# A graph-attention kernel on one core: row fetches and row stores shared anew between ScalarE and SyncE, and the turn of the sums moved from ScalarE to VectorE

## The chip, the cores and the metric

The kernel runs on one core of one Trainium2 chip. The metric is the device time of one launch in microseconds (us). TensorE (PE), VectorE (DVE), ScalarE (ACT), GpSimd (POOL) and SyncE (SP) each work through an instruction queue of their own and meet at semaphores; DMAs are issued by SP, ACT and POOL.

## The reference

There are 100000 nodes with 32 features and 25000 edges with a source and a destination node, sorted by destination; every edge has 2 heads of 32 attributes.

```python
h = maximum(layernorm(x), 0)
feat_src = (h @ W2s + b2s).reshape(n, 2, 32)
feat_dst = (h @ W2d + b2d).reshape(n, 2, 32)
en, ev = feat_src[src], feat_dst[dst]
e = sum(leaky_relu(en + ev, 0.2) * attn, -1)         # one score for an edge and head
ee = exp(e - segment_max(e, dst)[dst])
alpha = ee / maximum(segment_sum(ee, dst)[dst], 1e-9)
msg = softmax(en * edge_attr * alpha, -1)
g_sum = segment_sum(msg, dst).sum(heads)
out = x + (h + g_sum) @ W1 + b1
```

Most nodes have no incoming edge: their row is `x + h @ W1 + b1`. The other rows also get the sum over their edges.

## The kernel before

**Nodes.** All 100000 rows pass through in 13 chunks `m`: loaded to `xm`, normalised (VectorE and ScalarE), turned and multiplied by `W1` (TensorE), added, and written to `out` (`node_store`). ScalarE issues the loads from the fourth chunk on and all the stores.

**Edges.** The edges lie in 128 partitions and 196 columns, so one column is 128 edges. For each edge the rows of x of its source and its destination are brought to `ends`. Columns 0 to 63 are the first half, 64 to 195 the second; column 64 (`SHORT_COL`) is real in 40 partitions only. The rows of x come in two ways: POOL gathers a whole column (128 rows) with one indirect DMA on one side; SP and ACT fetch single rows of 128 bytes, one DMA each, whose address they first load into registers, 32 at a time. The source side of the last 7 columns (`SINGLE`) and the rows of the short column are SP's (896 and 80 DMAs), and that of the `FETCHED` columns before them is ACT's. `fetch_some(n)` is ACT's next n fetches, written between its other work.

**The edge loop.** 13 groups `g` of up to 16 columns (`GROUPS`) go through normalisation, products, score and products with the attributes. The first four are the first half (`GA` = 4). A semaphore `s_gather[g]` tells VectorE that POOL's gathers of group g have landed. After the first half comes its softmax, and beside groups 4 to 11 runs the last part of the first half, `third(t)`, in column groups t = 0 to 7 of 8 columns. After the edge loop come the second half's softmax and t = 8 to 18 of 12 columns.

**The last part, one column group.** VectorE forms `z`, ScalarE its exponential (`third_exp`), VectorE normalises it, sums the heads and scans along the columns, so that the last edge of a node holds the sum (`run_of`). The sums are turned from features-by-columns to columns-by-features (`run_t`): that is `third_turn`, on ScalarE. TensorE transposes them, ScalarE copies them to `ut` (`third_rows`), TensorE multiplies by `W1`, and VectorE adds them to `base` (`s_row` counts these). `base` then holds finished rows of `out`.

**The stores of these rows.** They start when all node stores have landed. POOL waits for `s_row` of a column group and stores its columns from `POOL0` = 10 on, one indirect DMA a column, after its last gather. Columns 0 to 5 (`STORED`), 28 rows of column 9 (`SHARED`, the column `SHARED_COL`) and the 40 of the short column are SP's, row by row, after its fetches. Columns 6 to 8 (`ASTORED`) and the other 100 rows of column 9 are ACT's: `store_some(n)` is its next n stores, written among the steps of the last part. The row addresses pass through DRAM to one partition (`store_idx`, which shares its memory with `sqm`).

The order on each engine is the order of the code; nothing reorders it.

Of the kernel before, what the change touches and what calls it, by code (L numbers as in the profile page):

```python
# [5 lines left out]
def gnn_kernel(nc, x, src, dst, edge_attr, W1, b1, W2s, b2s, W2d, b2d, attn, out):  # L6
    fp32, bf16, i32 = mybir.dt.float32, mybir.dt.bfloat16, mybir.dt.int32
    ALU, ACT, AX = mybir.AluOpType, mybir.ActivationFunctionType, mybir.AxisListType
    ds = bass.ds

    N, F = x.shape
# [11 lines left out]
    EP = 128  # L23
# [14 lines left out]

    FETCHED = 2
    FETCHED0 = SINGLE0 - FETCHED  # L40
# [6 lines left out]

    ASTORED = 3
    ASTORED_AT_ONCE = 32

    SHARED_COL = STORED + ASTORED
    SHARED = 28
    POOL0 = SHARED_COL + 1

    AT_SHORT = EP * STORED
    AT_SHARED = AT_SHORT + SHORT
    AT_ACT = AT_SHARED + EP
    STORE_ROWS = AT_ACT + EP * ASTORED
# [88 lines left out]
    with ctx:  # L147
# [163 lines left out]
        def block_of(t):  # L311

            return (0, t) if t < T3[0] else (1, t - T3[0])
# [254 lines left out]
        def _(sp):  # L568
# [9 lines left out]
            move(sp, 0, True)  # L578
            load_indices(sp, 1, dst_idx, dst, s_dst[1])
            load_attr(sp, 0, edge_attr, s_attr[0])  # L580
            for m in range(1, XB):
                move(sp, m, True)
            load_attr(sp, 1, edge_attr, s_attr[1])

# [19 lines left out]

            sp.wait_ge(s_row, 1 + (POOL0 - 1) // N3[0])
            sp.wait_ge(s_row_idx, 16)
            for b in range(XB):
                sp.wait_ge(s_store[b], 32 * len(range(b, M, XB)))
            for e0 in range(0, EP * STORED, STORED_AT_ONCE):
# [4 lines left out]
                for e, v in enumerate(nodes, e0):  # L614
                    p, j = e // STORED, e % STORED
                    sp.dma_start(out_bytes[ds(v, ROW_BYTES)], base[p:p + 1, j, :].bitcast(u8), bounds_check="skip_entire_dma"
                                 ).then_inc(s_single_scat, 16)
            for e0 in range(AT_SHARED, AT_SHARED + SHARED, STORED_AT_ONCE):
                e1 = min(e0 + STORED_AT_ONCE, AT_SHARED + SHARED)
                _, nodes = nc.values_load_multi_w_load_instructions(  # L620
                    store_idx[:, e0:e1], engines=[mybir.EngineType.SP], min_val=0,
                    max_val=(N - 1) * ROW_BYTES, skip_runtime_bounds_check_because="a DMA to NOWHERE is skipped")
                for p, v in enumerate(nodes, e0 - AT_SHARED):
                    sp.dma_start(out_bytes[ds(v, ROW_BYTES)], base[p:p + 1, SHARED_COL, :].bitcast(u8), bounds_check="skip_entire_dma"
                                 ).then_inc(s_single_scat, 16)
            sp.wait_ge(s_row, T0[1] + 1)
            for e0 in range(0, SHORT, STORED_AT_ONCE):
# [7 lines left out]
            sp.wait_ge(s_single_scat, 16 * (EP * STORED + SHARED + SHORT))  # L635

# [101 lines left out]
        def _(act):  # L738
            load_indices(act, 0, src_idx, src, s_src[0])
            load_indices(act, 1, src_idx, src, s_src[1])  # L740
            load_single(act, src, dst, s_single_idx)
# [6 lines left out]
            for dest, v in ((bias[:, 0:G * HF], b2s), (b2d_row, b2d), (bias[:, 2 * G * HF:NB], b1)):  # L748
                m = v.shape[0]
                act.dma_start(dest[0:PARTS[-1] + 1:PARTS[1], :],  # L750
                              bass.AP(tensor=v.tensor, offset=v.offset, ap=[[0, len(PARTS)], [0, G], [1, m]])).then_inc(s_w, 16)
            act.dma_start(attn_all, attn.rearrange("a h f -> a (h f)").to_broadcast([P, HF])).then_inc(s_w, 16)
            act.wait_ge(s_const, 1)
            act.wait_ge(s_w, WEIGHT_DMAS)
# [46 lines left out]
            def node_load(m):  # L801
                act.wait_ge(s_store[m % XB], 32 * (m // XB))
                move(act, m, True)


# [58 lines left out]

            def third_turn(t):
                k, u = block_of(t)
                act.wait_ge(s_run, t + 1)
                if t > 1:
                    act.wait_ge(s_tu, t - 1)
                nc.scalar.activation(run_t[k][u % 2], run_of[k][u % 2].rearrange("p f c -> p c f"), ACT.Copy).then_inc(s_runt, 1)  # L870

            def third_rows(t):
# [7 lines left out]
            act.wait_ge(s_scat_far, 2)  # L880
            for at, p1, c, n in ((0, EP, 0, STORED), (AT_SHORT, SHORT, POOL0, 1), (AT_SHARED, EP, SHARED_COL, 1), (AT_ACT, EP, STORED, ASTORED)):
                act.dma_start(scat_rows[at:at + p1 * n, :].rearrange("(p c) w -> p (c w)", c=n), scat_far[0:p1, c:c + n]
                              ).then_inc(s_scat_dram, 16)


            def rows_stored():
                act.wait_ge(s_row_idx, 16)
                act.wait_ge(s_row, 1 + (POOL0 - 1) // N3[0])
                for b in range(XB):
                    act.wait_ge(s_store[b], 32 * len(range(b, M, XB)))  # L890
                for e0 in range(AT_SHARED + SHARED, STORE_ROWS, ASTORED_AT_ONCE):
                    e1 = min(e0 + ASTORED_AT_ONCE, STORE_ROWS)
                    _, nodes = nc.values_load_multi_w_load_instructions(
                        store_idx[:, e0:e1], engines=[mybir.EngineType.Activation],
                        min_val=0, max_val=(N - 1) * ROW_BYTES, skip_runtime_bounds_check_because="a DMA to NOWHERE is skipped")
                    for e, v in enumerate(nodes, e0):
                        if e < AT_ACT:
                            p, j = e - AT_SHARED, SHARED_COL
                        else:
                            p, j = (e - AT_ACT) // ASTORED, STORED + (e - AT_ACT) % ASTORED  # L900
# [10 lines left out]
            for g, (c0, n) in enumerate(GROUPS):  # L911
                m = MBEFORE + g
                t = third_with(g)
                if m == M:

                    node_store(m - 1)
                act.wait_ge(s_ecent, g + 1)
                nc.scalar.activation(sqe[:, :, 0:n, :], xce[:, :, 0:n, :], ACT.Square).then_inc(s_esq, 1)
                fetch_some(8 if g < NG - 3 else EP * FETCHED)
                act.wait_ge(s_evar, g + 1)  # L920
                nc.scalar.activation(stde[:, 0:2 * n], vare[:, 0:2 * n], ACT.Sqrt, scale=1.0 / F, bias=eps[0:EP, :]).then_inc(s_estd, 1)
                if m < M:
                    node_store(m - 1)
                    node_square(m)
                if t is not None:
                    third_flags(t)
                    third_exp(t)
                edge_relu(g, 0)
                if m < M:
                    node_sqrt(m)  # L930
                for i in range(1, len(UNITS[g])):
                    edge_relu(g, i)
                for i in range(len(UNITS[g])):
                    edge_small(g, i)
                if t is not None:
                    third_turn(t)
                    third_rows(t)
                if g == GA - 1:
                    softmax_exp(0)
                if m < M:  # L940
                    node_relu(m, 4)
                if m - 1 + XB < M:
                    node_load(m - 1 + XB)
                if m == M - 1:

                    act.wait_ge(s_scat_dram, 64)
                    act.dma_start(store_idx, scat_rows.rearrange("(a p) w -> a (p w)", a=1)).then_inc(s_row_idx, 16)
# [8 lines left out]
            for t in range(T0[1], NG3):  # L956
                if t == BORDER[0]:
                    act.wait_ge(s_bz, 1)
                    nc.scalar.activation(border_er, border_er, ACT.Exp).then_inc(s_bexp, 1)
                else:  # L960
                    store_some(28)
                third_turn(t)
                store_some(2)
                third_rows(t)
                if t + 1 < NG3:
                    third_flags(t + 1)
                    store_some(8)
                    third_exp(t + 1)
            for _ in stored:
                pass  # L970
            act.wait_ge(s_act_scat, 16 * (STORE_ROWS - AT_SHARED - SHARED))

# [153 lines left out]
        def _(dve):  # L1126
# [355 lines left out]
            def third(t):  # L1482
# [53 lines left out]
                if t > 1:  # L1536
                    dve.wait_ge(s_runt, t - 1)
                V.tensor_tensor_scan(flat(now), flat(f_by_c(cont_f[t % 2][:], n)), flat(msg), 0.0, ALU.mult, ALU.add).then_inc(s_run, 1)
                yield
                dve.wait_ge(s_run, t + 1)  # L1540
                V.tensor_tensor(cl, now, close_ps[:, own].rearrange("p (a c) -> p a c", a=1).to_broadcast([EP, F, n]),
# [135 lines left out]
```

## Time and profile before

| what | value |
|---|---|
| median of 3 runs | 727.0 us (725.47 to 730.76) |
| the profiled execution | 730.31 us, span 728.6 us |
| POOL busy | 544.4 us (75%) in 574 instructions |
| DVE busy | 490.8 us (67%) |
| PE, ACT busy | 305.9 us (42%), 180.6 us (25%) |
| single-row DMAs of SP | 976 fetches, 836 stores |
| single-row DMAs of ACT | 256 fetches, 484 stores |

The span runs from the first to the last instruction that was recorded; the execution's own time also holds what lies around it. The issue of a DMA does not count as busy time, and neither does the load of an address into a register. A queue may therefore be full with an engine that looks idle.

### The profile page before, as it was taken

How to read it: one execution, taken by the hardware profiler on the slowest of the kernel's cores; microseconds unless marked ns; L12 is line 12 of the kernel's file. 1: busy time of each engine (PE TensorE's matmuls, PEld its weight loads, DVE VectorE, ACT ScalarE, POOL GpSimd, SP SyncE). 2: the span in 40 equal slices, each digit the busy share in tenths (PEclk: the TensorE clock that was granted, in tenths of full speed). 3: DMA queues.
4: the chain of work that ended last, by engine and by line, in shares of the span. 5: the costliest groups of instructions: out<-in, count | busy, mean ns of one | idle time of the engine just before them, and what ended most of it. 6: DMA issues, size and time to landing. Idle time of an engine off the chain costs nothing.

```text
span 728.6 us, 11078 instructions
## 1 busy us (share of the span) xinstructions
PE 305.9 (42%) x1873; PEld 251.8 (35%) x1873; DVE 490.8 (67%) x785; ACT 180.6 (25%) x267; POOL 544.4 (75%) x574
## 2 busy tenths in 40 slices
PE   0056555955663656464628262454011211119200
PEld 0056544734453536353526151343011211119100
DVE  6885479899858786868586665474756675896400
ACT  1222133223214242424242312141111211321100
POOL 6777777777777777777777777777777777777774
PEclk9996768879766969695959695766555555555555
DMA  3996475144114323323131211100000000000000
GB/s 60 289 187 122 121 127 114 28 128 114 27 30 111 71 70 70 72 66 75 19 94 15 70 41 16 14 12 9 9 9 11 13 14 13 13 14 15 12 13 7
DMA packets 29167, 42.22 MB, mean 58 GB/s; under 512 B 16364, under 2 KB 25589, under 8 KB 25840
## 3 DMA queue, kind: packets, MB, share of 16 engines
q10 hardware_dynamic: 6451, 22.84, 10.9%
q0 software_dynamic: 18176, 8.79, 8.5%
q1 hardware_dynamic: 4469, 9.88, 6.3%
q14 instruction: 56, 0.46, 0.2%
q8 instruction: 15, 0.25, 0.2%
HBM read 26.06 MB, written 16.04 MB: 58 GB/s over the span
## 4 chain that ended last, share of the span: by engine, by line
POOL 74%; issue 24%; DMA 0%; POOLq 0%
POOL ends L648 50%; POOL out_dram L711 25%; DMA src_idx<-in_src_dram 0%; POOLq L660 0%; POOLq L734 0%; POOLq L661 0%; POOLq L706 0%; POOLq L700 0%; POOLq L708 0%; POOLq L725 0%
## 5 line engine op out<-in xcount | busy, mean ns | idle before, releaser
L648 POOL DMA_INDIRECT ends<-in_x_dram,dst_idx x195 | 185.6, 952 | 59.5 <-issue 59.5
L711 POOL DMA_INDIRECT out_dram<-ends,scat_idx x185 | 180.2, 974 | 56.4 <-issue 56.4
L648 POOL DMA_INDIRECT ends<-in_x_dram,src_idx x186 | 175.9, 946 | 58.5 <-issue 56.4
L1023 PE MATMUL ps_te<-ident,xce 128*128 128x128 f32 x98 | 27.4, 434 | 154.1 <-DVE xce L1371 138.6
L1002 PE MATMUL ps_om<-w_blocks,htm 128*125 128x128 f32 x400 | 79.1, 326 | 0.0
L1023 PEld LDWEIGHTS ps_te<-ident,xce 128*128 128x128 f32 x98 | 17.5, 217 | 161.3 <-DVE xce L1371 141.0
L1002 PEld LDWEIGHTS ps_om<-w_blocks,htm 128*125 128x125 f32 x400 | 67.3, 212 | 0.0
L1047 PE MATMUL ps_te<-ident,ends 128*128 128x128 f32 x49 | 13.5, 394 | 123.9 <-ACT ends L870 118.9
L1314 DVE TENSOR_TENSOR xm<-ps_om,xm 125x512 f32<-125x512 f32 x50 | 33.3, 686 | 45.2 <-PE ps_om L1002 45.2
L1047 PEld LDWEIGHTS ps_te<-ident,ends 128*128 128x128 f32 x49 | 7.2, 190 | 128.0 <-ACT ends L870 121.4
L989 PE MATMUL ps_tm<-ident,xcm 125*128 125x125 f32 x184 | 31.7, 300 | 42.5 <-DVE xcm L1306 25.2
L777 ACT ACTIVATE htm<-ps_tm 128x500 f32<-128x500 f32 x50 | 29.3, 586 | 74.6 <-PE ps_tm L989 55.0
L1001 PE MATMUL ps_om<-bias_parts,ones 128*125 128x128 bf16 x200 | 47.1, 235 | 0.8 <-ACT htm L777 0.8
L989 PEld LDWEIGHTS ps_tm<-ident,xcm 125*128 125x128 f32 x184 | 23.4, 156 | 46.5 <-issue 25.7
L1089 PE MATMUL ps_s<-w2s_blocks,hte 128*128 128x256 f32 x98 | 39.3, 493 | 0.0
L1089 PE MATMUL ps_s<-w2d_blocks,hte 128*128 128x256 f32 x98 | 37.9, 477 | 0.0
L870 ACT ACTIVATE ends<-ends 128x384 f32<-128x384 f32 (+1 forms) x19 | 14.9, 782 | 91.0 <-issue 80.3
L1550 DVE TENSOR_TENSOR ends<-ps_b,ends 128x384 f32<-128x384 f32 (+1 forms) x19 | 9.4, 496 | 41.2 <-PE ps_b L1054 41.2
L795 ACT ACTIVATE small_s<-ps_s 128x512 f32<-128x512 f32 (+1 forms) x25 | 14.7, 588 | 84.2 <-PE ps_s L1089 84.2
L1361 DVE TENSOR_REDUCE ps_few<-ends 128x32 f32<-128x1024 f32 (+2 forms) x13 | 15.1, 1160 | 28.5 <-DMA ends<-in_x_dram,dst_idx 28.5
L1299 DVE TENSOR_REDUCE varm<-sqm 125x64 f32<-125x2048 f32 (+1 forms) x13 | 28.6, 2201 | 6.7 <-ACT sqm L764 6.7
L1293 DVE TENSOR_REDUCE ps_few<-xm 125x64 f32<-125x2048 f32 (+1 forms) x13 | 28.6, 2203 | 3.4 <-DMA xm<-in_x_dram 3.3
(218 smaller groups left out, 833.2 us busy)
## 6 DMA issues: line engine op xcount, KB each, us to landing
ends<-in_x_dram SPq DMA_DIRECT2D x976, 0.1 KB
out_dram<-ends SPq DMA_DIRECT2D x836, 0.1 KB
out_dram<-xm ACTq DMA_DIRECT2D x12, 896.0 KB
xm<-in_x_dram ACTq DMA_DIRECT2D x9, 896.0 KB
out_dram<-ends ACTq DMA_DIRECT2D x484, 0.1 KB
ends<-in_x_dram ACTq DMA_DIRECT2D x256, 0.1 KB
ends<-in_x_dram,dst_idx POOLq DMA_INDIRECT x195, 2.4
ends<-in_x_dram,src_idx POOLq DMA_INDIRECT x186, 2.4
```

The source lines that it names most:

```text
L648: nc.gpsimd.indirect_dma_start(ends[:, side, j, :], None, x, bass.IndirectOffsetOnAxis(ap=idx[:, j:j + 1], axis=0)).then_inc(done, 16)
L711: nc.gpsimd.indirect_dma_start(out, bass.IndirectOffsetOnAxis(ap=idx, axis=0), of, None, bounds_check=largest, oob_is_err=False).then_inc( ...
L777: nc.scalar.activation(htm[u % 2][:], ps_tm[:, 0:4 * PN], ACT.Relu).then_inc(s_htm, 1)
L989: t = nc.tensor.transpose(ps_tm[:, g * PN:(g + 1) * PN], flat(rows[:, a:a + G, :]), ident[0:PN, 0:PN])
L1001: nc.tensor.matmul(o, ones[:, 0:PN], biased("b1"), start=True, stop=False)
L1002: mm = nc.tensor.matmul(o, htm[u % 2][:, g * PN:(g + 1) * PN], w1_blocks[:], start=False, stop=True)
L1023: t = nc.tensor.transpose(ps_te[:, o * EP:(o + 1) * EP], flat(xce[:, side, c + a * G:c + (a + 1) * G, :]), ident[0:EP, 0:EP])
L1047: mm = nc.tensor.transpose(ps_te[:, a * EP:(a + 1) * EP], flat(run_t[k][u % 2][:, a * G:(a + 1) * G, :]), ident[0:EP, 0:EP])
L1089: mm = nc.tensor.matmul(o, rows_t[a], w[:], start=False, stop=f == len(factors) - 1)
L1293: V.reduce_sum(summ[:, 0:n], a, AX.X).then_inc(s_msum, 1)
L1299: V.reduce_sum(varm[:, 0:n], sq, AX.X).then_inc(s_mvar, 1)
L1314: V.tensor_tensor(o, ps_om[u % 2][0:PN, :], o, ALU.add).then_inc(s_done, 1)
```

## The change

- ACT fetches three columns instead of two (`FETCHED`), and POOL gathers one column fewer on the source side. In groups 0 to 3 ACT issues 12 fetches behind the square and 8 behind each of the four rectified units (8 and 4 before); in the later groups 8 and 5.
- Column 9 is wholly ACT's (`ASTORED` = 4). SP's part of it and the wait that went with it are gone.
- Around the last two edge groups ACT issues 8, 6 and 8 stores each. In the second half's last part 30 stores stand ahead of `third_rows` and 10 ahead of the exponential (28, 2 and 8 before).
- `third_turn` is gone from ACT. VectorE does the turn itself, right behind its scan.
- The second half's destination indices and attributes are loaded from ACT's queue instead of SP's, and its source indices behind the weights.

```diff
-    FETCHED = 2
+    FETCHED = 3
-    ASTORED = 3
-    SHARED_COL = STORED + ASTORED
-    SHARED = 28
-    POOL0 = SHARED_COL + 1
+    ASTORED = 4
+    POOL0 = STORED + ASTORED
@@ sync
             move(sp, 0, True)
-            load_indices(sp, 1, dst_idx, dst, s_dst[1])
             load_attr(sp, 0, edge_attr, s_attr[0])
             for m in range(1, XB):
                 move(sp, m, True)
-            load_attr(sp, 1, edge_attr, s_attr[1])
...
-            sp.wait_ge(s_row, 1 + (POOL0 - 1) // N3[0])
+            sp.wait_ge(s_row, 1)
...
-            for e0 in range(AT_SHARED, AT_SHARED + SHARED, STORED_AT_ONCE):
...
@@ scalar
-            load_indices(act, 1, src_idx, src, s_src[1])
             load_single(act, src, dst, s_single_idx)
...
+            load_indices(act, 1, src_idx, src, s_src[1])
             act.wait_ge(s_const, 1)
...
+            load_indices(act, 1, dst_idx, dst, s_dst[1])
+            load_attr(act, 1, edge_attr, s_attr[1])
...
+                if g >= NG - 2:
+                    store_some(8)
                 act.wait_ge(s_ecent, g + 1)
                 nc.scalar.activation(sqe[:, :, 0:n, :], xce[:, :, 0:n, :], ACT.Square).then_inc(s_esq, 1)
-                fetch_some(8 if g < NG - 3 else EP * FETCHED)
+                fetch_some((12 if g < GA else 8) if g < NG - 3 else EP * FETCHED)
                 act.wait_ge(s_evar, g + 1)
                 nc.scalar.activation(stde[:, 0:2 * n], vare[:, 0:2 * n], ACT.Sqrt, scale=1.0 / F, bias=eps[0:EP, :]).then_inc(s_estd, 1)
+                if g >= NG - 2:
+                    store_some(6)
...
                 if t is not None:
-                    third_turn(t)
                     third_rows(t)
...
                 if m < M:
-                    node_relu(m, 4)
+                    node_relu(m, 8 if g < GA else 5)
...
                 else:
-                    store_some(28)
-                third_turn(t)
-                store_some(2)
+                    store_some(30)
                 third_rows(t)
                 if t + 1 < NG3:
                     third_flags(t + 1)
-                    store_some(8)
+                    store_some(10)
                     third_exp(t + 1)
@@ vector, third(t)
                 V.tensor_tensor_scan(flat(now), flat(f_by_c(cont_f[t % 2][:], n)), flat(msg), 0.0, ALU.mult, ALU.add).then_inc(s_run, 1)
+                dve.wait_ge(s_run, t + 1)
+
+                if t > 1:
+                    dve.wait_ge(s_tu, t - 1)
+                V.tensor_copy(run_t[k][u % 2], now.rearrange("p f c -> p c f")).then_inc(s_runt, 1)
                 yield
```

The lines of the kernel move with it: `L901` before, ACT's row store, is `L881` now; `L877`, the copy to `ut`, is `L860`; `L863`, the exponential, is `L853`; the turn, `L870` on ACT, is `L1526` on VectorE.

On SyncE, at the end of its program (`sqm` is the memory of the row addresses), before:

```order
L616 DMA out_dram<-ends 1x128 x32
L620 TENSOR_LOAD sqm
L624 DMA out_dram<-ends 1x128 x28
L629 TENSOR_LOAD sqm [waits s_row]
L633 DMA out_dram<-ends 1x128 x32
L629 TENSOR_LOAD sqm
L633 DMA out_dram<-ends 1x128 x8
```

and now:

```order
L610 DMA out_dram<-ends 1x128 x32
L615 TENSOR_LOAD sqm [waits s_row]
L619 DMA out_dram<-ends 1x128 x32
L615 TENSOR_LOAD sqm
L619 DMA out_dram<-ends 1x128 x8
```

The short column's 40 stores follow the last of the six columns at once. On ScalarE, from the exponential of column group 9 to that of group 10, before:

```order
L863 ACTIVATE ends<-ends 128x768 [waits s_z]
L901 DMA out_dram<-ends 1x128 x26
L893 TENSOR_LOAD sqm
L901 DMA out_dram<-ends 1x128 x2
L870 ACTIVATE ends<-ends 128x384 [waits s_tu,s_run]
L901 DMA out_dram<-ends 1x128 x2
L877 ACTIVATE ut<-ps_te 128x384 [waits s_ou,s_tu]
L855 ACTIVATE cont_f<-cont_in 128x384 [waits s_run]
L901 DMA out_dram<-ends 1x128 x8
L863 ACTIVATE ends<-ends 128x768 [waits s_z]
```

and now:

```order
L853 ACTIVATE ends<-ends 128x768 [waits s_z]
L881 DMA out_dram<-ends 1x128 x12
L876 TENSOR_LOAD sqm
L881 DMA out_dram<-ends 1x128 x18
L860 ACTIVATE ut<-ps_te 128x384 [waits s_ou,s_tu]
L845 ACTIVATE cont_f<-cont_in 128x384 [waits s_run]
L881 DMA out_dram<-ends 1x128 x10
L853 ACTIVATE ends<-ends 128x768 [waits s_z]
```

The turn between the stores and the copy to `ut` is gone, and 40 stores stand in a group instead of 38. In the last edge group, ScalarE now:

```order
L881 DMA out_dram<-ends 1x128 x8
L900 ACTIVATE sqe<-xce 128x2x256 [waits s_ecent]
L903 ACT_TABLE_LOAD
L903 ACTIVATE stde<-vare,eps 128x16 [waits s_evar]
L881 DMA out_dram<-ends 1x128 x2
L876 TENSOR_LOAD sqm
L881 DMA out_dram<-ends 1x128 x4
L773 ACTIVATE hte<-ps_te 128x512 [waits s_b,s_te]
L881 DMA out_dram<-ends 1x128 x8
L781 ACTIVATE small_s<-ps_s 128x512 [waits s_leak,s_s]
```

No store stood there before. On VectorE, around the scan of a column group of the second half, now (before, the second row was not there, and the scan was followed by the reduce):

```order
L1521 SCALAR_TENSOR_TENSOR ends<-cont_f,ps_om 128x384 [waits s_runt,s_contf,s_carried]
L1526 COPY ends<-ends 128x384 [waits s_tu,s_run]
L1476 TENSOR_REDUCE ps_few<-er 128x24
L1478 TENSOR_TENSOR er<-er,ps_few 128x768 [waits s_mx3]
L1479 TENSOR_SCALAR floor<-full 128x24
```

The copy stands ahead of the first steps of the next column group.

## Rows read from the trace of the kernel before

**Rows 1.** Waits of POOL: total us, times, longest.
```profile
POOL ends L648 <- issue: 115.9, 380, 0.3
POOL out_dram L711 <- issue: 57.0, 187, 0.3
```

**Rows 2.** POOL in order of time: start, length, instruction.
```profile
441.48 0.94 POOL L648 DMA_INDIRECT ends<-in_x_dram,dst_idx  x1 [0.30 <-issue]
...
480.19 0.94 POOL L648 DMA_INDIRECT ends<-in_x_dram,dst_idx  x1 [0.30 <-issue]
481.43 1.01 POOL L711 DMA_INDIRECT out_dram<-ends,scat_idx  x1 [0.30 <-issue]
...
719.28 0.97 POOL L711 DMA_INDIRECT out_dram<-fix_rows,fix_idx  x1 [0.30 <-issue]
```

**Rows 3.** SP's DMA issues in order of time, from its single-row fetches on.
```profile
23.53 54.91 SPq L594 DMA_DIRECT2D ends<-in_x_dram  x80
80.69 380.03 SPq L602 DMA_DIRECT2D ends<-in_x_dram  x896
463.04 242.23 SPq L616 DMA_DIRECT2D out_dram<-ends  x768
707.21 5.56 SPq L624 DMA_DIRECT2D out_dram<-ends  x28
715.05 12.43 SPq L633 DMA_DIRECT2D out_dram<-ends  x40
```

**Rows 4.** ACT's last row stores.
```profile
687.01 27.30 ACTq L901 DMA_DIRECT2D out_dram<-ends  x70
```

**Rows 5.** SP early on: attribute loads, then fetches between 40 and 45.
```profile
19.76 1.44 SPq L504 DMA_DIRECT2D er<-in_edge_attr_2x_dram  x4
...
38.76 9.68 SPq L594 DMA_DIRECT2D ends<-in_x_dram  x2
```

**Rows 6.** VectorE's waits for loads and gathers: in total, and three in time.
```profile
DVE ps_few L1361 <- DMA ends<-in_x_dram,dst_idx: 28.5, 5, 9.1
...
33.49 2.29 DVE L1293 TENSOR_REDUCE ps_few<-xm 125x64 f32<-125x2048 f32 x1 [1.87 <-DMA xm<-in_x_dram]
...
323.73 1.23 DVE L1361 TENSOR_REDUCE ps_few<-ends 128x32 f32<-128x1024 f32 x1 [3.17 <-DMA ends<-in_x_dram,dst_idx]
...
443.85 1.23 DVE L1361 TENSOR_REDUCE ps_few<-ends 128x32 f32<-128x1024 f32 x1 [9.15 <-DMA ends<-in_x_dram,dst_idx]
```

**Rows 7.** VectorE in column group 9: the scan and the addition of rows.
```profile
546.90 0.95 DVE L1538 TENSOR_TENSOR_SCAN ends<-cont_f,ps_om 128x384 f32<-128x384 f32 x1
...
557.76 0.56 DVE L1550 TENSOR_TENSOR ends<-ps_b,ends 128x384 f32<-128x384 f32 x1 [5.15 <-PE ps_b L1054]
```

**Rows 8.** ACT in column group 9: stores, the turn, the copy to `ut`.
```profile
542.80 10.76 ACTq L901 DMA_DIRECT2D out_dram<-ends  x28
553.67 0.87 ACT L870 ACTIVATE ends<-ends 128x384 f32<-128x384 f32 x1 [10.10 <-issue]
...
555.53 0.49 ACT L877 ACTIVATE ut<-ps_te 128x384 f32<-128x384 f32 x1 [0.99 <-PE ps_te L1047]
```

**Rows 9.** ACT: four fetches behind a unit, and the last node store.
```profile
111.26 1.29 ACTq L815 DMA_DIRECT2D ends<-in_x_dram  x4
...
434.73 0.77 ACTq L563 DMA_DIRECT2D out_dram<-xm  x2
```

**Rows 10.** ACT at the squares of the last two edge groups.
```profile
474.49 0.84 ACT L918 ACTIVATE sqe<-xce 128x768 f32<-128x768 f32 x1 [10.44 <-DVE xce L1363]
...
494.94 0.63 ACT L918 ACTIVATE sqe<-xce 128x512 f32<-128x512 f32 x1 [5.21 <-DVE xce L1363]
```

**Rows 11.** A VectorE copy, the gather beside it, and POOL's longest store.
```profile
14.75 0.36 DVE L1241 COPY cont_in<-cont 128x196 f32<-128x196 f32 x1
...
14.04 0.94 POOL L648 DMA_INDIRECT ends<-in_x_dram,src_idx  x1 [0.30 <-issue]
...
517.33 1.18 POOL L711 DMA_INDIRECT out_dram<-ends,scat_idx  x1 [0.30 <-issue]
```

More of the change, by code:

```diff
@@ L46, in gnn_kernel @@
     ROW_BYTES = 4 * F
-    ASTORED = 3
+    ASTORED = 4
     ASTORED_AT_ONCE = 32
-    SHARED_COL = STORED + ASTORED
-    SHARED = 28
-    POOL0 = SHARED_COL + 1
+    POOL0 = STORED + ASTORED
     AT_SHORT = EP * STORED
-    AT_SHARED = AT_SHORT + SHORT
-    AT_ACT = AT_SHARED + EP
+    AT_ACT = AT_SHORT + SHORT
     STORE_ROWS = AT_ACT + EP * ASTORED
@@ L617, in _ @@
                                  ).then_inc(s_single_scat, 16)
-            for e0 in range(AT_SHARED, AT_SHARED + SHARED, STORED_AT_ONCE):
[L619 to L625, printed above, removed]
             sp.wait_ge(s_row, T0[1] + 1)
@@ L634, in _ @@
                                  ).then_inc(s_single_scat, 16)
-            sp.wait_ge(s_single_scat, 16 * (EP * STORED + SHARED + SHORT))
+            sp.wait_ge(s_single_scat, 16 * (EP * STORED + SHORT))
         @block.gpsimd
@@ L863, in third_exp @@
                 nc.scalar.activation(z[k], z[k], ACT.Exp).then_inc(s_ez, 1)
[L865 to L870, printed above, removed]
             def third_rows(t):
@@ L880, in _ @@
             act.wait_ge(s_scat_far, 2)
-            for at, p1, c, n in ((0, EP, 0, STORED), (AT_SHORT, SHORT, POOL0, 1), (AT_SHARED, EP, SHARED_COL, 1), (AT_ACT, EP, STORED, ASTORED)):
+            for at, p1, c, n in ((0, EP, 0, STORED), (AT_SHORT, SHORT, POOL0, 1), (AT_ACT, EP, STORED, ASTORED)):
                 act.dma_start(scat_rows[at:at + p1 * n, :].rearrange("(p c) w -> p (c w)", c=n), scat_far[0:p1, c:c + n]
@@ L890, in rows_stored @@
                     act.wait_ge(s_store[b], 32 * len(range(b, M, XB)))
-                for e0 in range(AT_SHARED + SHARED, STORE_ROWS, ASTORED_AT_ONCE):
+                for e0 in range(AT_ACT, STORE_ROWS, ASTORED_AT_ONCE):
                     e1 = min(e0 + ASTORED_AT_ONCE, STORE_ROWS)
@@ L896, in rows_stored @@
                     for e, v in enumerate(nodes, e0):
[L897 to L900, printed above, removed]
+                        p, j = (e - AT_ACT) // ASTORED, STORED + (e - AT_ACT) % ASTORED
                         act.dma_start(out_bytes[ds(v, ROW_BYTES)], base[p:p + 1, j, :].bitcast(u8), bounds_check="skip_entire_dma"
@@ L932, in _ @@
                     edge_relu(g, i)
+                if g >= NG - 2:
+                    store_some(8)
                 for i in range(len(UNITS[g])):
@@ L944, in _ @@
                 if m == M - 1:
-                    act.wait_ge(s_scat_dram, 64)
+                    act.wait_ge(s_scat_dram, 48)
                     act.dma_start(store_idx, scat_rows.rearrange("(a p) w -> a (p w)", a=1)).then_inc(s_row_idx, 16)
@@ L970, in _ @@
                 pass
-            act.wait_ge(s_act_scat, 16 * (STORE_ROWS - AT_SHARED - SHARED))
+            act.wait_ge(s_act_scat, 16 * (STORE_ROWS - (AT_ACT)))
         @block.tensor
@@ L1538, in third @@
                 V.tensor_tensor_scan(flat(now), flat(f_by_c(cont_f[t % 2][:], n)), flat(msg), 0.0, ALU.mult, ALU.add).then_inc(s_run, 1)
+                dve.wait_ge(s_run, t + 1)
+                if t > 1:
+                    dve.wait_ge(s_tu, t - 1)
+                V.tensor_copy(run_t[k][u % 2], now.rearrange("p f c -> p c f")).then_inc(s_runt, 1)
                 yield
-                dve.wait_ge(s_run, t + 1)
                 V.tensor_tensor(cl, now, close_ps[:, own].rearrange("p (a c) -> p a c", a=1).to_broadcast([EP, F, n]),
```

## The prediction

> **What bounds the kernel now.** I read four views, in this order. First the waits of GpSimd's queue (POOL): it issues 381 gathers of x rows and then 187 scattered stores, and every idle stretch between two of them is 0.3 us of issue; nothing else stops it after the first indices have landed [rows 1]. A gather takes 0.94 us and starts 1.25 us after the one before it, a store 0.97 and 1.28 (1.277 over many). The last gather is followed by the first store with no gap, and the last store ends at 719.28 + 0.97 = 720.25 [rows 2]. So POOL sets the pace, but the span is 728.6. The second view, SyncE's queue (SP) in order of time, shows what fills the last 8 us: 768 stores from 463.04 on, 28 of the shared column at 707.21, 40 of the short column from 715.05 to 715.05 + 12.43 = 727.48 [rows 3]. The span ends 1.12 later. ScalarE's own stores end at 687.01 + 27.30 = 714.3 [rows 4]. Two queues are thus near the end: SP's last, POOL's 7.2 us ahead of it. The third view, VectorE's waits, shows how far it is ahead of the gathers, the fourth, ScalarE in order of time, where it has room.
>
> **SP, the change that moves the end.** Its 28 shared stores go, and the indices they load. Between the issue of the first of them and the first of the short column lie 715.05 - 707.21 = 7.84 us. All else unmoved, SP issues its last at 719.64 and the span would end at 719.64 + 1.12 = 720.8. It should start earlier too: eight load issues go ahead of its fetches (four cost 1.44, so 2.9 together), and 4.3 MB of edge attributes (128 x 8448 elements of 4 bytes) no longer stand in its queue ahead of the fetches, two of which took 9.68 us there [rows 5]. From fetches to stores it runs without a stop (80.69 + 380.03 = 460.7, then 463.04) [rows 3], so an early start is kept. Bound: 0 to 25 us (the time of the jam); I need only "not negative". The looser wait on the first row group never ended last. What could hold the first store is the last node store, issued at 434.73 [rows 9]; it has 463.04 less 437.5 (with 2 us to land, an estimate from the 1.4 below), some 25 us to spare.
>
> **POOL.** One column fewer of gathers, 1.25 us. POOL stores from column 10 on as before. Last store then ends at 720.25 - 1.25 = 719.0. A gather issued at 441.48 ended at 442.42 and released VectorE at 443.85 [rows 2, 6]: 1.4 us to land. I take the same for a store, and 0.3 to close: the span ends at 720.7. This and SP's 720.8 less its head start both say that POOL now ends last, at about 720.7: **7.9 us off the span**.
>
> **ScalarE.** It issues 28 more stores (512 for 484) and 128 more fetches. In column group 9 (the second of 12 columns) 28 stores took 10.76 us with one index load among them, and the turn came only then, at 553.67, though VectorE's scan had ended at 546.90 + 0.95 = 547.9; the row copy followed at 555.53, and VectorE added the rows at 557.76 [rows 7, 8]. Now 30 stores stand there and the row copy comes right after them: two more stores cost about 0.6 (0.3 each by the 28 and one load of 2.3, the gap between SP's 460.7 and 463.04), the turn (0.87) and the wait for TensorE behind it (0.99) go from ScalarE, since VectorE turns as soon as its scan is done. Two more stores stand ahead of the exponential, 0.6. Net about -0.7 us a group, so 11 groups don't get longer. 44 stores move into the last two edge groups, where ScalarE idled 10.44 and 5.21 us ahead of the squares [rows 10]: the batches of 8 ahead of them (2.3 us, 4.6 with a load) are covered. The batches of 6 behind the square roots are not, 1.7 us and 4.0 us with an index load; half of the latter hides behind TensorE. I take +3.7 us, and 1 more ahead of the softmax's exponentials. ScalarE's tail shrinks from 70 stores to 36, so it ends near 700 to 705.
>
> **VectorE.** 19 copies come in. None of that form is in the trace; the nearest are a 128x384 operation of 0.56 us and a 128x196 copy of 0.36 [rows 7, 11]. So 0.3 to 0.56 each; I take 0.5, in all 9.5 us of busy time. In the second half VectorE waited 5.15 us for TensorE in such a group [rows 7], which hides it. In the first half eight of them (4 us) count as lateness.
>
> **Lateness, and whether it reaches POOL.** Up to 320 us VectorE never waits for a gather of an edge group; from 323.73 on it does five times, 28.5 us in all [rows 6]. That is the room for whatever delays the edge groups. The additions: four early groups with 20 more fetches each; four fetches take 1.29 [rows 9], so 6.4, and 0.6 index loads of 2.3, together 7.8 us a group; much of it falls where ScalarE waits, so 0 to 31 us, I take 12. The edge attributes now load from ScalarE's queue beside node chunk 1, for which VectorE already waited 1.87 until 33.49 [rows 6]: from 19.9 on it may get half the engines, 0 to 13.6 us, I take 4. Later groups: one more fetch a unit, 4 x 0.32 x 6 = 7.7 at most, and the turns, 4; I take 7. Sum 23 (bounds 0 and 56), less than 28.5. In the second half POOL comes to column group 9 after 54 + 1 + 11 stores: 481.43 + 66 x 1.277 = 565.7, and its rows were added at 558.3, 7.4 earlier [rows 2, 7]. With the gather gone (-1.25), the last edge groups (-4.7) and the shorter chain (+3.0 by then) some 4.5 remain. POOL waits only beyond 28.5 + 4.5 = 33 us of lateness.
>
> **Turns against POOL.** POOL's operations are 0.94 and 0.97 nearly throughout; the longest of its stores took 1.18, 0.21 more, with small VectorE steps beside it, and the gather beside the 128x196 copy took 0.94 [rows 2, 11]. So a turn costs POOL 0 to 0.21, in all 0 to 4; I take 0, nearest to the copy. The Trainium skill ("SBUF — State Buffer", Who interferes with whom) says that an fp32 copy within SBUF on VectorE can hold the port pair through which GpSimd writes descriptors, and that the second to issue is blocked fully. By that the turns would cost up to their whole length; the gather beside the copy does not show it, and this is the third rival.
>
> **Against which time.** The profiled execution took 730.31, 1.71 more than its span; by the sum it becomes 722.4. The median shown is 727.0, and the three runs lie between 725.47 and 730.76. If their spread is SP's (all three lie above 722.4, as they must when SP ends last), POOL's 722.4 stands for all; if a run is faster in all queues alike, the median gives 727.0 - 7.9 = 719.1. I take 721.5, nearer to the first.
>
> **Rivals.**
> 1. *SP still ends last.* The same queues share the DMA engines, and ScalarE now issues 128 + 28 more; if SP loses 3 to 5 us by it and gains no head start, the span ends at 724 to 726: about 725 us on this scale. Against it: SP only leaves work.
> 2. *Slower: POOL waits for rows.* If little of ScalarE's extra fetching hides, lateness is 45 rather than 23, POOL waits 12 us at column group 9: 721.5 + 12 = 733.5. It decides from 33 us on, and from 41 on the kernel is slower than before. For it: VectorE had no wait for gathers before 320 us, so nothing absorbs a delay there at once. Against: ScalarE idles in each of these groups.
> 3. *Slower: the turns stop POOL.* At a full hold 11 x 0.56 + 8 x 0.38 (two thirds of the columns) = 9.2 us: 731. The row against it is the unstretched gather.
> 4. *More than forecast:* all queues shift together and SP's head start is kept where POOL has some of its own: below 718.5.
>
> **Chances.** Forecast 0.71 (718.5 to 724.5, which takes in a small cost of the turns), rival 1 0.06, rival 2 0.08, rival 3 0.08, rival 4 0.07. The range 717.5 to 727 holds the forecast, rival 1 and part of 4. A measurement of this kernel tells a change of about 1%, 7.3 us, from none: 719.7 and below is rival 4 and 0.23 of the forecast, 0.30; above 734.3 lies half of rival 2 and some of 3, 0.06; 0.64 between.
>
> **What the changed profile should show.** SP's last store issued before 719.6, with its first at or before 463; POOL without any wait but issue, last store ending at 719.0; ScalarE's last stores before 710; VectorE's waits for gathers in the later groups down from 28.5 to some 5; 19 copies of 0.3 to 0.55 us; POOL's mean at 0.95 and 0.97. The forecast is wrong if POOL shows waits for VectorE at the second half's rows, if its mean grows, or if SP's last store is later than 720.

## The result: slower by 0.65%

| kernel | median | range | ratio to before (95%) |
|---|---|---|---|
| before | 726.7 us, 8 runs | 723.8 to 730.8 | |
| changed | 731.4 us, 8 runs | 728.9 to 732.3 | 1.0065 (1.0038 to 1.0093) |

The forecast was 721.5, with a range of 717.5 to 727. The kernel went the other way, by 4.7 us, and outside the range. The changed kernel's profiled execution took 729.70 us, span 727.7, and lies at the low end of its runs, as that of before (730.31) lies at the high end of its own: set against each other alone, the two profiles would put the changed kernel 0.6 us ahead.

The waits of POOL after the change (total, times, longest), which answer to [rows 1], and its steps in time, which answer to [rows 2]:

```profile
POOL ends L634 <- issue: 115.3, 378, 0.3
POOL out_dram L697 <- issue: 56.7, 186, 0.3
POOL out_dram L697 <- DVE ends L1537: 3.4, 1, 3.4
```

```profile
554.70 0.97 POOL L697 DMA_INDIRECT out_dram<-ends,scat_idx  x1 [3.42 <-DVE ends L1537]
...
722.50 0.97 POOL L697 DMA_INDIRECT out_dram<-fix_rows,fix_idx  x1 [0.30 <-issue]
```

POOL now waits once for rows, 3.4 us at column group 8, and ends its last store at 723.47. Without that wait it would have ended near 720.05, a microsecond after the forecast 719.0. But it is not last. SP's queue after the change ([rows 3] before):

```profile
19.35 56.71 SPq L588 DMA_DIRECT2D ends<-in_x_dram  x80
78.32 381.79 SPq L596 DMA_DIRECT2D ends<-in_x_dram  x896
469.76 242.62 SPq L610 DMA_DIRECT2D out_dram<-ends  x768
714.55 12.03 SPq L619 DMA_DIRECT2D out_dram<-ends  x40
```

From its first to its last row store SP needs 714.55 + 12.03 - 469.76 = 256.8 us, 7.6 less than before (264.4), which is the 28 stores. It begins its fetches 4.2 us earlier. But it ends them at 460.1, only 0.6 us earlier, and the first store comes 9.6 us later, at 469.76 instead of 463.04; before, that gap was 2.3 us, the load of the first addresses. 469.76 + 256.8 + 1.1 to close = 727.7, the span. Who holds SP is in its own list of waits, which has no such entry before the change (`L602` is its wait for all node stores), and in one row of ScalarE, which answers to [rows 9]:

```profile
SPq L602 <- DMA out_dram<-xm: 7.4, 1, 7.4
```

```profile
464.32 0.79 ACTq L559 DMA_DIRECT2D out_dram<-xm  x2
```

The last node store is issued 29.6 us later than before (434.73), and row stores start only when all node stores have landed; SP's first follows it by 5.4 us. Two places of VectorE's timeline show how it came to be so late; [rows 6] answer to them. The first is the load of node chunk 1, the second the starts of the first, the sixth and the eleventh edge group (start, length, and in brackets the idle time and its releaser):

```profile
47.62 2.30 DVE L1276 TENSOR_REDUCE ps_few<-xm 125x64 f32<-125x2048 f32 x1 [16.87 <-DMA xm<-in_x_dram]
...
94.48 1.22 DVE L1344 TENSOR_REDUCE ps_few<-ends 128x32 f32<-128x1024 f32 x1
...
284.00 1.22 DVE L1344 TENSOR_REDUCE ps_few<-ends 128x32 f32<-128x1024 f32 x1
...
464.21 1.22 DVE L1344 TENSOR_REDUCE ps_few<-ends 128x32 f32<-128x1024 f32 x1
```

Chunk 1 is there 14.1 us later (47.62 against 33.49). The first edge group starts at 94.48 instead of 82.64, and by the sixth (284.00 against 248.11) the lag is 35.9 us. The eleventh shows no wait for a gather, where before it had waited 9.15: all 28.5 us of those waits are gone, and VectorE's list of waits holds none for a gather. Part of what came in between is ScalarE's. Its timeline in the run-up to the third group, eight fetches behind a unit and the next unit:

```profile
157.40 5.33 ACTq L805 DMA_DIRECT2D ends<-in_x_dram  x8
162.83 0.59 ACT L763 ACTIVATE htm<-ps_tm 128x500 f32<-128x500 f32 x1 [4.91 <-issue]
```

A unit waits for fetches being issued (2.5 us for eight, 5.3 with an index load), and TensorE waits for the unit and VectorE for TensorE.

### The profile page after: what moved, and what is told of

Its sections match the earlier page's. It is cut to its first block, busy times and chain, and to the rows that moved or that the text cites. A ratio compares the mean times of both kernels' runs of the same rounds, so it can differ in the third digit from the quotient of the medians.

```text
span 727.7 us, 11335 instructions
## 1 busy us (share of the span) xinstructions
PE 316.1 (43%) x1873; PEld 257.9 (35%) x1873; DVE 500.9 (69%) x804; ACT 166.6 (23%) x248; POOL 544.7 (75%) x573
## 4 chain that ended last, share of the span: by engine, by line
DVE 23%; POOL 18%; PE 16%; ACTq 14%; issue 12%; DMA 9%; ACT 7%; SPq 0%; POOLq 0%; DVEq 0%
POOL out_dram L697 18%; ACTq L805 7%; PE ps_s L1072 5%; DMA xm<-in_x_dram 4%; DMA out_dram<-xm 4%; PE ps_om L985 3%; ACTq L800 2%; DVE xcm L1279 2%; DVE xcm L1289 2%; PE ps_tm L972 2%; ACTq L881 2%; PE ps_te L1006 2%; DVE xm L1297 1%; DVE ps_few L1276 1%; DVE leak L1362 1%
## 5 line engine op out<-in xcount | busy, mean ns | idle before, releaser
L985 PE MATMUL ps_om<-w_blocks,htm 128*125 128x128 f32 x400 | 83.3, 336 | 0.0
L985 PEld LDWEIGHTS ps_om<-w_blocks,htm 128*125 128x125 f32 x400 | 70.4, 221 | 0.0
L1037 PE MATMUL ps_b<-w_blocks,ut 128*128 128x128 f32 x98 | 23.8, 400 | 44.2 <-ACT ut L860 44.2
L860 ACT ACTIVATE ut<-ps_te 128x384 f32<-128x384 f32 (+1 forms) x19 | 8.5, 445 | 125.3 <-issue 80.6
L1037 PEld LDWEIGHTS ps_b<-w_blocks,ut 128*128 128x128 f32 x98 | 19.1, 282 | 50.5 <-ACT ut L860 50.5
L984 PEld LDWEIGHTS ps_om<-bias_parts,ones 128*125 128x125 bf16 x200 | 31.6, 158 | 9.3 <-issue 9.3
```

The source lines that it names most:

```text
L984: nc.tensor.matmul(o, ones[:, 0:PN], biased("b1"), start=True, stop=False)
L985: mm = nc.tensor.matmul(o, htm[u % 2][:, g * PN:(g + 1) * PN], w1_blocks[:], start=False, stop=True)
L1037: mm = nc.tensor.matmul(ps_b[0:EP, a * G * F:(a + 1) * G * F], ut[:, a * EP:(a + 1) * EP], w1_blocks[:], start=True, stop=True)
```

## Experiments

All times below are medians of 4 to 10 runs; "before" was run again beside each set, with medians of 726.6 to 728.1 us. "Last node store" and "first row store" are issue times in the profiled execution, "SP's last" is the end of its last issue, "sixth group" the start of that edge group on VectorE.

| run | edit | time us | ratio to before (95%) | sixth group | last node store | SP's first row store | SP's last |
|---|---|---|---|---|---|---|---|
| before | | 726.7 | | 248.1 | 434.7 | 463.0 | 727.5 |
| changed | | 731.4 | 1.0065 (1.0038 to 1.0093) | 284.0 | 464.3 | 469.8 | 726.6 |
| e1 | changed, loads back on SP | 723.7 | 0.9958 (0.9928 to 0.9988) | 271.8 | 452.2 | 458.1 | 714.7 |
| e2 | changed, fetches late | 733.8 | 1.0109 (1.0055 to 1.0164) | 263.6 | 465.5 | 471.3 | 727.8 |
| e3 | changed, turn on ScalarE | 734.2 | 1.0119 (1.0063 to 1.0175) | 283.4 | 460.5 | 465.9 | 722.6 |
| e4 | e1 and e2 | 723.7 | 0.9969 (0.9945 to 0.9993) | 248.1 | 450.5 | 458.4 | 714.9 |
| e5 | changed, loads on ScalarE but later | 726.1 | 0.9995 (0.9969 to 1.0021) | 280.7 | 459.4 | 465.1 | 721.5 |
| e6 | before, loads on ScalarE | 727.7 | 1.000 (0.9971 to 1.0028) | 260.7 | 436.5 | 459.9 | 724.5 |
| e7 | before, turn on VectorE | 726.3 | 0.9994 (0.997 to 1.0017) | 248.4 | 436.1 | 459.4 | 723.4 |
| e8 | before, third column fetched | 724.4 | 0.9982 (0.9953 to 1.001) | 272.6 | 448.5 | 462.5 | 726.7 |
| e9 | before, e6 and e8 | 734.1 | 1.009 (1.0063 to 1.0117) | 285.7 | 460.0 | 465.4 | 730.0 |
| e10 | e1 and e3 | 724.1 | 0.9955 (0.9931 to 0.998) | 270.4 | 447.7 | 459.1 | 715.5 |

**e1, the loads back on SP.**

```diff
@@ sync
             move(sp, 0, True)
+            load_indices(sp, 1, dst_idx, dst, s_dst[1])
             load_attr(sp, 0, edge_attr, s_attr[0])
             for m in range(1, XB):
                 move(sp, m, True)
+            load_attr(sp, 1, edge_attr, s_attr[1])
@@ scalar
-            load_indices(act, 1, dst_idx, dst, s_dst[1])
-            load_attr(act, 1, edge_attr, s_attr[1])
```

> The changed kernel with the second half's attribute and destination index loads back on SyncE's queue, where they were before the change; all else as changed. Theory A (those loads on ScalarE's queue delay node chunk 1 by some 14 us, the edge groups by 12, the last node store and with it SyncE's first row store): the first edge group starts at 82 to 85 us instead of 94.5, the last node store comes near 452 instead of 464.3, SyncE's stores start right behind its fetches near 463 instead of 469.8 and end near 720, GpSimd does not wait, and the time is 722 to 725 us. Theory B (ScalarE's extra early fetches are the cause by themselves): the last node store stays within 4 us of 464 and the time at 729 to 732. Theory C (the turns on VectorE slow GpSimd or VectorE): 729 to 732 as well.

Theory A held: the time lies in its range and the last node store comes at 452.18, as it said. The first edge group starts at 78.38, SP's stores at 458.11 and their end at 714.7, each some 4 to 5 us earlier than expected. Chunk 1 comes at 31.81, and SP goes from its fetches into its stores with nothing but the load of the addresses between. POOL ends last:

```profile
31.81 2.29 DVE L1274 TENSOR_REDUCE ps_few<-xm 125x64 f32<-125x2048 f32 x1 [1.05 <-DMA xm<-in_x_dram]
...
452.18 0.79 ACTq L559 DMA_DIRECT2D out_dram<-xm  x2
...
458.11 242.38 SPq L612 DMA_DIRECT2D out_dram<-ends  x768
702.67 12.01 SPq L621 DMA_DIRECT2D out_dram<-ends  x40
...
719.40 0.97 POOL L699 DMA_INDIRECT out_dram<-fix_rows,fix_idx  x1 [0.30 <-issue]
```

This is the version that beats both: 723.7 us, 7.6 below the changed kernel and 0.4% below the one before. Its ten runs lie between 723.3 and 724.8, while those of before spread over 7 us.

**e2, the fetches moved from the early groups to the late ones.**

```diff
-                fetch_some((12 if g < GA else 8) if g < NG - 3 else EP * FETCHED)
+                fetch_some(8 if g < NG - 3 else EP * FETCHED)
...
-                    node_relu(m, 8 if g < GA else 5)
+                    node_relu(m, 4 if g < GA else 9)
```

> The changed kernel with its 384 row fetches spread the other way: 8 and 4 at the places of the first four edge groups as before the change, 8 and 9 in the later ones. Theory B (early fetches): groups 0 to 4 come 12 us later than before the change, not growing to 31; the last node store is at 450 to 456 and the time 723 to 726. Theory A: the 12 us of the start stay, and the later groups now carry the fetches, so the lateness at the last node store is still over 22 us, and the time 728 to 731.

Theory B fell, and theory A's 728 to 731 was too low: 733.8 (four runs, 730.9 to 735.3), no faster than the changed kernel. The sixth group comes 20 us earlier, but the late groups give it all back: the last node store is at 465.45. In both of these spreads the fetches cost the edge loop about the same in all.

**e3, the turn back on ScalarE.**

```diff
@@ scalar
                     store_some(30)
+                third_turn(t)
                 third_rows(t)
@@ vector, third(t)
-                V.tensor_copy(run_t[k][u % 2], now.rearrange("p f c -> p c f")).then_inc(s_runt, 1)
```

> The changed kernel with the turn of the sums back on ScalarE (behind the 30 stores), nothing else undone. Theory C (the turns cost): the time falls by 3 us or more and GpSimd's mean store falls from 977 to 974 ns. Theories A and B: the last node store stays near 464, the chain of the second half is longer by about 2 us a column group, GpSimd waits longer than 3.4 us, and the time is 731 to 735.

As theories A and B had it. POOL's waits in this run:

```profile
POOL out_dram L697 <- DVE ends L1542: 11.1, 8, 2.4
```

The last node store is 3.9 us earlier (460.5); the eight copies that VectorE no longer has in the edge loop account for 3.1 of it at 0.39 each. POOL's mean store is 974 ns, as theory C had it, but the time did not fall. In the second half the chain is longer, POOL waits in eight column groups and ends last, at 728.4. Ten column groups take 161.0 us instead of 147.3, 1.4 us longer each. With this lag the turn on VectorE is a gain (734.2 against 731.4; e3 has four runs, from 731.6 to 736.6).

**e4, e1 and e2 together.**

> Both edits: attribute loads back on SyncE's queue and the fetches spread late. If the two delays add, VectorE waits for gathers again in the later groups, SyncE's stores start near 463 and end by 720, GpSimd's last store ends at 719, and the time is 721 to 723, GpSimd's floor. If theory A alone was enough, it is the same as the run with the loads back. If something else holds the end (theory C), 728 or more.

723.7 again, with no wait of POOL, and slightly above the 721 to 723 expected. VectorE has no wait for gathers, where the expectation had them come back, and SP's stores start at 458.4 instead of 463. The time is that of e1: once SP and POOL both run through, 20 us more or less of lag at the sixth group change nothing.

**e5, the loads on ScalarE's queue but behind the node prologue.**

```diff
             node_load(MBEFORE - 2 + XB)
+            load_indices(act, 1, dst_idx, dst, s_dst[1])
+            load_attr(act, 1, edge_attr, s_attr[1])
```

> The changed kernel with the second half's destination indices and attributes still loaded from ScalarE's queue, but issued behind the node prologue (near 100 us) instead of ahead of it. Theory A1 (what costs is that they run beside node chunk 1): chunk 1 is there by 31 to 33 us, the first edge group starts at 76 to 82, the last node store comes before 455, SyncE's stores start by 460, and the time is GpSimd's floor, 722.5 to 724.5 us. Theory A2 (what costs is ScalarE's queue: row fetches and node loads stand behind the 4.3 MB in it): the delay only moves, the first edge groups are late by 10 us or more, and the time is 727 or above.

Both theories saw a half. Chunk 1 is in time (31.01), and the first edge group starts at 80.97. But then the 4.3 MB stand in the queue through which ScalarE also stores and loads nodes; in the second group it waits for a node store to land:

```profile
132.06 1.06 ACT L898 ACTIVATE sqe<-xce 128x1024 f32<-128x1024 f32 x1 [11.16 <-DMA out_dram<-xm]
```

The third group starts at 160.5, 16.5 us later than before; in e8, with the fetches alone, it is 10.7 later. SP's fetches end at 446.9, but its list of waits has 16.0 us for the node stores. SP's first store is at 465.13, and the time lies between: 726.1. This is neither of the two times that the theories gave.

**e6, e8 and e9: one delay, the other, and both.** e6 is the load part alone on the kernel before, e8 the third fetched column with its early fetches alone.

```diff
@@ e6 and e9, sync
-            load_indices(sp, 1, dst_idx, dst, s_dst[1])
-            load_attr(sp, 1, edge_attr, s_attr[1])
@@ e6 and e9, scalar
-            load_indices(act, 1, src_idx, src, s_src[1])
...
+            load_indices(act, 1, src_idx, src, s_src[1])
...
+            load_indices(act, 1, dst_idx, dst, s_dst[1])
+            load_attr(act, 1, edge_attr, s_attr[1])
@@ e8 and e9
-    FETCHED = 2
+    FETCHED = 3
...
-                fetch_some(8 if g < NG - 3 else EP * FETCHED)
+                fetch_some((12 if g < GA else 8) if g < NG - 3 else EP * FETCHED)
...
-                    node_relu(m, 4)
+                    node_relu(m, 8 if g < GA else 5)
```

> The kernel before with one part of the change: the second half's destination indices and attributes loaded from ScalarE's queue ahead of the node chunks, its source indices behind the weights. Theory A: chunk 1 comes 14 us late, the first edge group starts near 95, but VectorE's waits for gathers absorb it (12.6 us until the last node store): last node store at 437 to 441 instead of 434.7, below SyncE's fetches, so the time is that of the kernel before or up to 4 us less, as SyncE's fetches start earlier. The rival: this move alone makes it slower, 729 or more.

> The kernel before with the third fetched column on ScalarE (12 and 8 fetches in the first four groups, 8 and 5 later) and nothing else. Lateness from the fetches alone is 20 to 24 us at edge group 5, the last node store comes at 444 to 452, still ahead of 458, so SyncE's stores start at 463 as before and the time is unchanged, 725 to 728 us. If the fetches alone are enough for the loss, the last node store is past 458 and the time 729 or more.

> The kernel before with two parts of the change together: the attribute and index loads on ScalarE's queue and the third fetched column with its early fetches. Each alone left the time where it was. Theory A+B (two delays that add, against one reserve that each alone does not use up): the last node store comes at 461 to 466, SyncE's first row store at 467 to 471, some 5 us behind it, and since SyncE still has the 28 shared stores, the time is 735 to 740 us. The rival (the loss sits in the rest of the change, the stores or the turn): the last node store stays below 455 and the time is 724 to 729.

Alone, neither costs anything that these runs can tell (e8's median, 724.4, is even below the 725 to 728 expected): e6's lag of 12.5 us at the fifth and sixth groups is 1.8 at the last node store, the rest having gone into the waits for gathers; e8's 24.5 us is 13.8 there, and 448.51 is still ahead of SP's last fetch. Together the lag is 37.6 us at the sixth group and 25.2 at the last node store, and SP waits 4.0 us for the node stores:

```profile
459.95 0.79 ACTq L563 DMA_DIRECT2D out_dram<-xm  x2
...
465.38 242.34 SPq L614 DMA_DIRECT2D out_dram<-ends  x768
709.65 5.56 SPq L622 DMA_DIRECT2D out_dram<-ends  x28
717.53 12.51 SPq L631 DMA_DIRECT2D out_dram<-ends  x40
```

734.1 us, slightly under the 735 to 740 expected, with the last node store at 460.0 instead of 461 to 466 and the first row store at 465.4 instead of 467 to 471. The two parts together, without the stores and the turn, are enough for the loss. In the profiles the rest of the change takes 7.6 us from SP and gives 4.4 back by a later last node store; the medians differ by 2.7, but their intervals overlap.

**e7, the turn alone on the kernel before, and e10, e1 with the turn back on ScalarE.**

> The kernel before with the turn of the sums on VectorE and nothing else. SyncE's queue sets its end, and the turns do not touch it: 725 to 728 us, GpSimd without a wait and its mean store within 5 ns of 974. Theory C (the turns stop GpSimd): stores of 990 ns or more in the mean and the time 730 or more.

> The version with the loads back on SyncE's queue, and also the turn of the sums back on ScalarE behind the 30 stores. If the chain of the second half is what the turn on VectorE is for, GpSimd waits for VectorE's rows in several column groups for 5 us or more in all, its last store ends near 726, and the time is 727 to 731 instead of 723.7. If the turn is free on either engine, the time stays at 723 to 725.

e7's edit is the change's own part, e10's that of e1 and e3. e7 is as before, with a mean store of 978 ns and no wait of POOL. In e10 the second of the two expectations held: POOL does not wait at all, and the time is 724.1, that of e1 within the scatter. The longer chain is real (VectorE adds the last group's rows at 700.5 instead of 689.9), but there is room for it once the edge loop is not late.

**One gate sorts all runs.** SP's list of waits has an entry for the node stores in those five versions whose last node store is issued at 459.4 or later (changed 7.4 us, e2 11.2, e3 5.3, e5 16.0, e9 4.0) and in none of the other seven, where it comes at 452.2 or earlier.

## Why the prediction was wrong

**What bounds the kernel: right.** SP ended last before, POOL 7.2 us ahead of it. In e1, e4 and e10, where nothing else comes between, the time is 723.7 to 724.1 with spans of 721.4 to 723.3, against 720.7 forecast for the span. The 1.25 us of the gather that POOL no longer has do not show there: its last store ends at 719.8 to 721.8, against 720.25 before.

**SP's 28 stores: right in size** (7.84 forecast, 7.6 measured). **SP's head start: mostly wrong.** The fetches begin 4.2 us earlier, but end only 0.6 us earlier. The jam that I had read as the attributes standing ahead of the fetches in SP's queue did not go with them: the first 80 fetches take 56.71 us instead of 54.91. It goes only in e5, where the attributes load from 86 us on (the 896 fetches behind then take 395.1 instead of 381.8):

```profile
19.62 29.93 SPq L588 DMA_DIRECT2D ends<-in_x_dram  x80
```

**The first step that failed: SP's first store comes no later than before, with "some 25 us to spare".** It was the condition of SP's sum ("not negative"), and it did not hold. I had named the last node store as the gate, and its room was nearly right (25 us forecast, 23 with the measured 5.4 from node store to row store). I then never carried the lateness to it. "Lateness, and whether it reaches POOL" asks of POOL alone. SP's gate lies earlier in the edge loop, where only 12.6 of the 28.5 us of waits for gathers have been used up (3.17, 4.46 and 4.98), so SP is held from 12.6 + 23, some 35 us of lateness on.

**The second, without which the first would have cost nothing: the lateness was taken as 23, and was 42.** The last node store is 29.6 us late, and 12.6 us of waits had gone by then: 42.2 in the terms of the sum. My 23 would have stayed below the 35. The terms, with what they measured: at the fifth edge group, behind the four early ones, the fetches alone cost 20.2 us (e8; I took 12, bound 0 to 31), the loads alone 12.5 (e6; I took 4, bound 0 to 13.6), the whole change 31.6. The later groups and turns add the other 10.6 (I took 7). The loads lay near their upper bound. The argument "much of it falls where ScalarE waits" did not hold for most of the fetches: before, the units of the third group's run-up started 1.4 to 1.7 us apart with four fetches of 1.2 between, so little idle time was left; now they start 2.7 to 5.5 us apart.

**How this makes the loss.** In the two profiles the first store comes 6.7 us later and SP needs 7.6 less, so they show no loss. But that of before is one of its slowest runs. e6 and e7, which have the 28 stores too, were profiled near the median of before (727.3 and 726.5) and have their first store at 459.9 and 459.4. Measured from there the changed kernel's first store is about 10 us later; less the 7.6 this leaves 2.3 to 2.7, an estimate, where the profiled executions differ by 2.4 to 3.2. The other 1.7 us of the 4.7 lie between the changed kernel's profiled execution and its median, and no trace shows what they are.

**POOL's threshold: too low.** I had POOL wait at column group 9, beyond 33 us of lateness. With 42 it waited 3.4, at column group 8, so the threshold was about 39.

**ScalarE's stores: right in direction.** From the eleventh to the thirteenth edge group VectorE took 45.9 us, against 49.6 less 6.7 of waiting before: 3.0 more, where I took 3.7. ScalarE's last store ends at 712.3, not 700 to 705.

**The turns: right in size.** They took 0.39 us for 256 columns and 0.49 for 384, and 0.60 once, for 0.3 to 0.56 each. POOL's mean store went from 974 to 977 ns, but it says nothing of the turns: in e6, e9 and e10, which have no turn on VectorE, it is 979. One has to look at single steps. The store with the longest stretch, with the turn beside it (VectorE, then POOL):

```profile
692.77 0.49 DVE L1526 COPY ends<-ends 128x384 f32<-128x384 f32 x1
...
692.83 1.29 POOL L697 DMA_INDIRECT out_dram<-ends,scat_idx  x1 [0.31 <-issue]
```

The store began 0.06 us into the turn and took 0.32 us longer than usual; my bound was 0.21. In seven places of this trace a POOL step began well inside a turn, and each was longer by 0.03 to 0.32 us, by roughly what was left of the turn less 0.1. Where POOL's step began almost with the turn, it went the other way. In e1 the step kept its 0.94 us and the turn took 0.46 instead of 0.39:

```profile
294.92 0.46 DVE L1524 COPY ends<-ends 128x256 f32<-128x256 f32 x1
...
294.96 0.94 POOL L636 DMA_INDIRECT ends<-in_x_dram,src_idx  x1 [0.30 <-issue]
```

That is the mechanism which the Trainium skill describes ("SBUF — State Buffer", Who interferes with whom): whichever comes first holds the pair. The seven places of the changed kernel agree with it, which the one gather beside the 128x196 copy could not show. In e1's pair the turn is recorded 0.04 us ahead and is still the one that takes longer, so at such a distance the records do not tell which came first. But only steps that begin inside a turn pay, and all seven together cost 0.8 us. The third rival (9.2 us) had them all pay in full. Longer stretches were there without any turn: the gather at 386.06 of the kernel before took 1.38 us, beside a VectorE scan.

**The chain of the second half: right that it does not get longer.** In column group 9, ScalarE's 30 stores and the row copy went from 554.01 to 565.1, and the rows were added 13.0 us after those of group 8, instead of 17.8. Over the ten groups behind group 8, though, it is 147.3 us instead of 149.2: 0.2 less a group, not 0.7.

**The rivals.** Rival 2, POOL waits for rows, had part of the cause (the early fetches; the load of the attributes it does not name) and the sign, and gave 733.5 where 731.4 was measured; but its place was wrong, so the near number is luck. The larger wait was SP's, 7.4 us, not POOL's 3.4. I gave it 0.08. Rival 1 (0.06) had SP end last, which it did, but by a loss of 3 to 5 us to shared DMA engines. SP's 768 stores lost nothing of the kind: they took 242.6 us instead of 242.2.

**The scale.** I took 721.5 between two readings, 722.4 if the spread of the runs is SP's and 719.1 if it is every queue's. The runs of e1 and e4, in which POOL ends last and never stands for long, lie within 1.5 us around 723.7; those of before spread over 7. So the first reading was the better one, and low by 1.3. The fastest runs of before (723.3 to 724.9, nine of the 19 beside e1) lie where POOL's end would put them: 720.25, 1.6 to close as in e1, and 1.7 outside the span make 723.6, an estimate. That leaves the kernel little to gain in those runs.

## What to carry to other kernels

Where several delays draw on one reserve, measure the reserve at each gate that depends on it, in the order in which the work reaches them, and hold the sum of all delays against the nearest. Two parts that each cost nothing alone (1.000 and 0.998) cost 0.9% together, so an edit tested alone says only that it is within the reserve. A bulk load moved to a second queue is not moved out of the way: here it delayed what the first queue was bringing in, and, moved later (e5), a node store that ScalarE had to wait for; whether by its place in that queue or by its share of the DMA engines, e5 does not separate.

## What the runs showed of the hardware

**Bytes moved to another queue still delay the first one.** With 4.3 MB of attributes behind node chunks 1 and 2 in SP's queue, chunk 1 is there at 31.8 to 33.5 us (before, e1). With the same bytes in ScalarE's queue from 18.7 us on, it is there at 46.0 to 48.0 (changed, e6, e9), although it was issued 1.6 to 3.0 us earlier. This is what the Trainium skill says ("Trainium Kernel Development and Optimization", Key Constraints): DMAs from several queues run on the same 16 engines and interleave, and issuing from a second saves issue time alone. The three traces agree that they share, with 14 us as the price between before and changed. So do SP's first 80 fetches: 53 to 57 us in the eleven versions that load the second half's attributes beside them from either queue, 29.9 in the one that does not (e5).

**The scatter of a kernel's time goes with the queue that ends last.** With POOL last and never standing for long, ten runs of e1 lie between 723.3 and 724.8. The runs of before, where SP ended last in the profiled one, lie between 723.3 and 731.0. SP issues some 1,800 single-row DMAs there, one behind the other, and among the profiles its 976 fetches end anywhere from 455.8 (e1) to 460.7 (before), and at 446.9 in e5. That the scatter of before comes from these fetches is likely but not shown, as only one of its runs was traced.
